# A transformer block with NVFP4 weights: the last output projection moved between the first two gate/up quads

### What is the reference?

```python
mod = (_silu(c) @ wmod).reshape(1, 6, 1, -1)
sa, ca, ga, sb, cb, gb = (mod[:, i] for i in range(6))
ga = (2 * (ga >= 0) - 1) * jnp.maximum(jnp.abs(ga), 0.25)    # gb likewise
h = _layernorm(x) * (1 + ca) + sa
q, k, v = split(h @ Wqkv + bqkv)
x = x + ga * (lightning_attn(q, k, v, slopes) @ Wout + bout)
h = _layernorm(x) * (1 + cb) + sb
gate, up = h @ dequant(Wg).T, h @ dequant(Wu).T
x = x + gb * ((gelu(gate) * up) @ dequant(Wd).T)
```

### What was edited?

- The output projection of chunk 15 leaves the middle of gate/up quad 0 and stands between quads 0 and 1. On VectorE its residual moves behind the z products of quad 0, followed by the normalisation of chunk 15; the LN2 transposes of chunk 15 move one product later in quad 1.
- In the last slot the scores stand ahead of the LN2 transposes of chunk 13, and the lo part of chunk 12's LN2 output moves behind the masking of the last slot's scores; the lo parts of chunks 13 to 15 move to quads 0 to 2.
- GpSimd's lo parts of parked units are called at the head of the next slot, and those of unit 4 behind the last slot.
- The copy of the second gate row stands ahead of the query and key tiles of slot 4.
- The reload of the parked units is split into two transfers with a semaphore each.

```diff
@@ sync
             sp.wait_ge(pre_out, 32 * GU)
+            sp.wait_ge(qk_mm, NU * 8)
+            sp.dma_start(wa[:, 0:GU_ELEMS], w0[:, 0:GU_ELEMS]).then_inc(pre_back[0], 16)
             sp.wait_ge(v_mm, NCH)
-            sp.dma_start(wa.rearrange("p (a n) -> p a n", a=2)[:, :, 0:GU_ELEMS],
-                         w0.rearrange("p (a n) -> p a n", a=2)).then_inc(pre_back, 16)
+            sp.dma_start(wa[:, W_HALF:W_HALF + GU_ELEMS], w0[:, GU_ELEMS:2 * GU_ELEMS]).then_inc(pre_back[1], 16)
@@ gpsimd, slot(n)
                     pre_sums(pre)
+                if not odd and 0 < pre <= GU:
+                    pre_lo(pre - 1)
                 if n > 1:
                     token_sums(n - 2)
...
                     ln2_rstd(n - 1)
-                if odd and 0 <= pre < GU:
-                    pre_lo(pre)
-                if n == NCH - 2:
-                    unit_lo(0, GU, wa)
...
-            ln2_rstd(NCH - 1)
@@ gpsimd, chunk
+                    if first and j == 0:
+                        unit_lo(0, GU, wa)
                     if first and j < 2:
                         token_sums(NCH - 2 + j)
+                    if first and j == 0:
+                        ln2_rstd(NCH - 1)
@@ scalar, slot(n)
                 att_hi(n)
+                if n == 4:
+                    mod_rows(1)
                 if n < NCH - 2:
                     for i in (range(0, 6), range(6, 8))[n % 2]:
                         qk_out(n // 2 + 1, i)
-                if n == 4:
-                    mod_rows(1)
@@ scalar, chunk
-                    if first and j < 2:
-                        modulate2(NCH - 2 + j)
+                    if first and j == 0:
+                        modulate2(NCH - 2)
                     act.wait_ge(m6_mm, s + 1)
                     nc.scalar.copy(B[2], B[1]).then_inc(v_copied, 1)
+                    if first and j == 1:
+                        modulate2(NCH - 1)
@@ vector, slot(n)
+                if n == NCH - 1:
+                    lo2(n - 3)
...
-                if n > 1:
+                if 1 < n < NCH - 2:
                     lo2(n - 2)
@@ vector, chunk
-                    if first and j in (1, 2):
+                    if first and j < 3:
                         lo2(NCH - 3 + j)
                     if first and j == 0:
-                        residual(NCH - 1)
                         pre_decode(UNITS - 1)
...
+                    if first and j == 0:
+                        residual(NCH - 1)
+                        k = links[0] - base
+                        ln2_normalise(NCH - 1)
                     for b in range(2):
                         dve.wait_ge(zhi_done, s * 2 + (b + 1))
...
-                    if first and j == 0:
-                        ln2_normalise(NCH - 1)
@@ tensor, slot(n)
-                if n > 1:
+                if 1 < n < NCH - 1:
...
                     ln2(n - 2)
...
                 scores(n)
+                if n == NCH - 1:
+                    ln2(n - 2)
@@ tensor, gate_up
                 if isinstance(s, int) and s == 0:
                     ln2(NCH - 2)
-                    out_proj(NCH - 1)
+                pe.wait_ge(q_copied, s + 1)
+                product(1, par, t, a, S2, T2).then_inc(m6_mm, 1)
                 if isinstance(s, int) and s == 1:
                     ln2(NCH - 1)
-                pe.wait_ge(q_copied, s + 1)
-                product(1, par, t, a, S2, T2).then_inc(m6_mm, 1)
@@ tensor, first quads
-            pe.wait_ge(pre_back, 16)
             for j in range(QUADS):
+                if j < 2:
+                    pe.wait_ge(pre_back[j], 16)
                 if j % 2 == 0:
                     pe.wait_ge(hlo_done[1], j // 2 * GC + GC)
                 gate_up(j, 0, j // 2, j % 2, start=(j == 0))
+                if j == 0:
+                    out_proj(NCH - 1)
```

More of the change, by code:

```diff
@@ L178, in adaln_block_kernel @@
         in_unit = [sem("in_unit0"), sem("in_unit1")]
-        pre_out, pre_back = sem("pre_out"), sem("pre_back")
+        pre_out, pre_back = sem("pre_out"), [sem("pre_back0"), sem("pre_back1")]
         out_done = sem("out_done")
```

### What did one profiled run look like?

One profiled execution on the slowest core, in us unless ns is written; L12 is line 12 of the kernel. 1 busy time (PEld: TensorE's weight loads), 2 busy tenths in 40 slices (PEclk: granted clock), 3 DMA queues, 4 the chain that ended last, 5 costly groups with the idle time before them and its releaser, 6 DMA issues.

```text
span 1229.7 us, 26696 instructions
## 1 busy us (share of the span) xinstructions
PE 1186.7 (97%) x10638; PEld 864.6 (70%) x10638; DVE 929.8 (76%) x1400; ACT 589.9 (48%) x1083; POOL 343.9 (28%) x399
## 2 busy tenths in 40 slices
PE   4889999999899999999999999999999999999998
PEld 3557666666777777777777777777777777777775
DVE  7878788877688768857885786688668857885555
ACT  5535456553555445444554554355445444544433
POOL 2322244443343114302520441044124303420000
PEclk9999999999999999999999999999999999999999
DMA  9310111113111001100110111011001100100001
GB/s 328 135 35 3 36 49 49 49 50 138 31 38 36 18 18 35 34 18 22 47 36 2 35 34 35 18 35 34 19 18 34 34 18 29 41 0 1 35 34 68
DMA packets 26655, 53.24 MB, mean 43 GB/s; under 512 B 2496, under 2 KB 4544, under 8 KB 26304
## 3 DMA queue, kind: packets, MB, share of 16 engines
q1 hardware_dynamic: 26560, 51.93, 12.6%
HBM read 44.06 MB, written 7.86 MB: 42 GB/s over the span
## 4 chain that ended last, share of the span: by engine, by line
PE 87%; DVE 8%; ACT 2%; POOL 1%; issue 1%; DMA 0%; SPq 0%; POOLq 0%; ACTq 0%; DVEq 0%
PE banks L1274 47%; PE banks L1088 12%; PE banks L1090 12%; PE banks L1089 12%; DVE mp L946 2%; PE banks L1080 1%; DVE ht L799 1%; DVE h L812 1%; PE banks L1213 1%; PE banks L1207 1%; DVE wa L806 0%; DVE stage L762 0%; PE banks L1075 0%; ACT banks L531 0%; DVE wb L832 0%
## 5 line engine op out<-in xcount | busy, mean ns | idle before, releaser
L1274 PE MATMUL banks<-h,wa 128*128 (+1 forms) x2688 | 300.7, 273 | 3.2 <-DVE mp L1036 3.2
L1274 PE MATMUL banks<-h,wb 128*128 (+1 forms) x2688 | 298.7, 273 | 0.4 <-issue 0.4
L1274 PEld LDWEIGHTS banks<-h,wa 128*128 128x128 f16 x2688 | 263.7, 98 | 41.5 <-DVE mp L1036 3.5
L1274 PEld LDWEIGHTS banks<-h,wb 128*128 128x128 f16 x2688 | 262.9, 98 | 38.0 <-issue 1.3
L1024 DVE TENSOR_TENSOR banks<-banks,mp 128x512 f32<-128x512 f32 x64 | 44.6, 697 | 166.0 <-ACT mp L686 166.0
L1040 DVE TENSOR_TENSOR mp<-mp 128x512 f16<-128x512 f32 x128 | 152.8, 1219 | 3.7 <-ACT mp L712 0.3
L444 POOL TENSOR_TENSOR wb<-ht,wb 128x896 f16<-128x896 f32 (+1 forms) x48 | 85.1, 1793 | 137.7 <-ACT wb L601 137.7
L695 ACT ACTIVATE mp<-banks 128x512 f32<-128x512 f32 x128 | 70.8, 596 | 100.7 <-DVE banks L1026 100.7
L1029 DVE SCALAR_TENSOR_TENSOR mp<-mp,banks 128x512 f32<-128x512 f32 x128 | 82.2, 683 | 46.4 <-ACT mp L695 46.4
L398 POOL TENSOR_TENSOR ht<-ht 128x256 f32<-128x256 f32 x28 | 20.3, 726 | 306.0 <-DVE ht L874 306.0
L1088 PE MATMUL banks<-wa 128*128 128x256 f16 (+1 forms) x320 | 97.3, 304 | 8.9 <-DVE wb L832 6.2
(11 more groups left out here) (165 smaller groups left out, 1832.2 us busy)
## 6 DMA issues: line engine op xcount, KB each, us to landing
stage<-codes SPq DMA_DIRECT2D x48, 256.0 KB
stage<-scales SPq DMA_DIRECT2D x48, 256.0 KB
h<-wmod SPq DMA_DIRECT2D x6, 1024.0 KB, 7.0
xs<-x SPq DMA_DIRECT2D x8, 512.0 KB, 7.9
out<-xs SPq DMA_DIRECT2D x16, 256.0 KB, 2.2
wa<-w SPq DMA_DIRECT2D x1, 3584.0 KB, 13.6
h<-wqkv SPq DMA_DIRECT2D x3, 1024.0 KB, 10.6
w<-wb SPq DMA_DIRECT2D x4, 448.0 KB, 2.9
```

The lines of the kernel that those rows point to most:

```text
L1274: ins = T_.matmul(out_, w[ws], h[hs], start=start and m == 0 and th == 0 and k == 0, stop=False, skip_group_check=True)
```

### How fast was the old version?

| | before |
|---|---|
| median of 3 runs | 1231.51 us (1227.66 to 1232.6) |
| profiled execution, its own time | 1231.51 us |
| profiled execution, span | 1229.7 us |
| TensorE busy | 1186.7 us (97%) |
| VectorE busy | 929.8 us (76%) |
| ScalarE busy | 589.9 us (48%) |
| GpSimd busy | 343.9 us (28%) |
| share of the chain that ended last: PE, DVE | 87%, 8% |

### What did the forecast say?

TensorE, busy almost without a break, was taken to bound the kernel, so only waits and slow stretches around the hand-over could be won back: 1.6 + 3.2 + 1.8 + 1.0 - 0.6 = 7.0 us, from 1231.5 to 1224.5 us, range 1221 to 1229.

### What happened to the run time?

New time over old: 0.9955, so close to no change.

The changed kernel takes 1226.31 us (median of 20 runs, 1221.32 to 1228.34), the kernel before 1231.58 us (20 runs, 1227.66 to 1233.21). The ratio is 0.9955 with a 95% interval of 0.9947 to 0.9964: 0.45% faster, or 5.3 us. The profiled execution took 1227.85 us with a span of 1226.0 us.

The account below looks back on a forecast made before the run.

Parts of the forecast that it names:

- the likelier side: Whole kernel: faster by over 0.5%, chance 0.57, against 0.39 for within 0.5% and 0.04 for slower by over 0.5%.
- the last slot: Last slot: TensorE's 1.6 us wait for chunk 13's normalised tokens vanishes, with scores ahead and unit 4's lo parts moved behind.
- The hand-over's size: Between the first two quads: 3.2 us wait for first z goes, 1.8 us of lower clock returns, 0.6 us wait appears.
- The clock: Right after the first-z wait: 24 products take 4.45 us at clock 0.62, against 2.62 us earlier; 1.8 us comes back.
- the second part of the reload of parked units: Reload of parked units: splitting it only takes away a risk, with no term in the sum.
- The gate row: Gate row copied by ScalarE: the 1.0 us wait goes, as the copy stands ahead of the slot's query and key tiles.
- The new wait: Quad 1: last transposes need residual, statistics and normalisation, about 3.2 us behind second z; TensorE arrives some 0.6 us early.
- The lo parts of the parked units: GpSimd's order: they move nowhere, since the end of one slot and the head of the next are the same place.
- The danger that it named: Hand-over: unit 5's decoding keeps first z late, last transposes wait the full 3.2 us at lowered clock; about 1234 us.

### Why was the prediction right on the time and wrong on two of its steps?

The forecast was 1224.5 us from a sum of 7.0 us; measured were 1226.31 us and 5.3 us, a gain of 0.45% (interval 0.36% to 0.53%), so just short of the 0.5% that was held the likelier side. Of the 1.8 us between forecast and result, 1.4 us lie in one term, the last slot.

**The main cause of the measured gain** is where TensorE makes the last output projection. Inside quad 0 its 2.9 us stood ahead of the products on which ScalarE's copy and the GELU chain of that quad hang; then TensorE ran out of products, waited 3.2 us for the first z, and worked on at a lower clock. Behind quad 0 the same 2.9 us fill the time in which the chain runs. From the pair of products that opens quad 0 to the first product of the first down projection TensorE takes 27.59 us before and 23.37 us after: 4.22 of the 5.3 us. With only the projection put back inside quad 0 the stretch took 27.40 us, the wait was 3.0 us and the kernel took 1229.23 us. VectorE's new order is needed beside it, as the last residual reads the projection: left ahead of the chain, it would hold the chain up until the projection is made.

**The hand-over's size was right, its reason was not.** The sum had 3.2 us of wait and 1.8 us of lower clock, less a new wait of 0.6 us: 4.4 us for the measured 4.22. The prediction put the wait down to VectorE, where the last residual and the decoding of unit 5 stood ahead of the GELU chain. The trace before already spoke against that: ScalarE's copy, which the chain needs, ended at 308.99 us (308.41 + 0.58), and VectorE began the chain at 309.43 us, so its own queue held the chain up by less than 0.5 us. With VectorE's new order and the projection still inside quad 0, VectorE stood idle for 3.71 us and the wait stayed. With both orders changed the chain starts 3.2 us sooner behind the opening pair (8.29 us in place of 11.49 us), where the prediction had some 4 us. That the size came out all the same is partly luck: the change moved both orders at once, so the term didn't depend on which of them was to blame.

**The clock.** In the kernel before, the wait of 3.2 us was followed by a mean granted clock of 0.62, between the two levels of 1.2 and 2.4 GHz; with the wait gone the clock is 1.00 behind the first z. In both runs that brought the wait back it fell again: to 0.63 over the next 24 products with the whole hand-over put back (4.34 us), and to 0.71 over the next 36 with the projection alone put back (5.76 us in place of 4.09 us). So counting the slow stretch as part of the wait's price was right, though the 2.62 us that the prediction set against 4.45 us belong to as many products of the same kind and not to the same ones. The Trainium skill, in "TensorE: Matmul & The Clock Gate", Part 1 (The HAM clock gate), names the same two levels and an idle array as what leads to the lower one; these traces agree, with 0.62 to 0.71 behind waits of 3.0 to 3.2 us and 1.00 without them.

**The last slot gave 0.2 us where the sum had 1.6 us.** This is the term that made the sum too large. The wait for the normalised tokens did vanish, but a stall of 1.23 us in TensorE's supply of instructions took its place. While the second part of the reload of parked units, which the prediction had put at nothing, and the next unit's codes and scales held the DMA engines (a share of 0.94 from 286 to 290 us), the packet of instructions that TensorE needed next started more than 3 us behind the start of slot 14's read-out. In the four traces with the stall TensorE went on 2.4 to 2.7 us after the start of that packet. Before the change the packet came as late (3.2 to 3.4 us), but TensorE waited for the tokens first and got to the product in question only 2.7 us or more after the packet, so nothing showed. With those transfers held back until the last slot's read-out was done, the packet started under 1 us behind the start of slot 14's read-out, the stall was gone, and the last slot (from that start to the pair that opens quad 0) took 8.54 us in place of 9.94 us, against 10.13 us before the change. With the old order put back in the last slots alone, the wait of 1.6 us was back, the stall was gone and the slot took 10.12 us. The prediction had read the wait's end but not what else would have been late at that moment. The Trainium skill, in "Runtime: NRT & Kernel Launch", section Instruction fetch mechanics, says that the sequencer fetches blocks of 16 KiB by a DMA queue of its own and that crossing into a new block is mostly hidden; the packet of 0.02 MB agrees with the size, and the 1.23 us is a place where it is not hidden. That the packet queued behind data packets in the engines themselves is the likely reading; the runs show only that it came late with those transfers there and on time without them.

**The gate row** was put at 1.0 us. The wait of 1.0 us went, and TensorE gained 1.15 us from the read-out of slot 4 to that of slot 5, of which 0.24 us were given back in the next slot; by the end of attention it was worth 0.85 us, as the run with only this copy put back shows (171.70 us in place of 170.85 us from the read-out of slot 4 to that of slot 15).

**The new wait** for the last chunk's tokens was put at 0.6 us and came to 0.2 us, and a wait of 0.2 us for z stayed beside it.

**The rest.** The lo parts of the parked units keep their place in GpSimd's order, as the prediction said. The danger that it named, unit 5's decoding keeping the first z late, did not come about: VectorE had finished the decoding and stood idle for 0.89 us until ScalarE's copy, which the chain needs, had ended.

### What carries over to other kernels?

When an engine waits for a chain on others, look for work of its own that stands ahead of the products that start this chain: moved behind them, the same work can fill the wait. Before the last engine in the chain is blamed, compare when its other input arrived. And a wait that is taken away may have hidden another latency at the same moment, here the fetch of instructions under a burst of data transfers; large transfers that are not urgent are better started where no such fetch falls due. Here holding them back took 1.4 us off the last slot and added nothing to the hand-over.

### What did the runs show of the hardware that was not expected?

- TensorE's instructions come by DMA and can be late: with the DMA share at 0.94 the packet of 0.02 MB started some 2.5 to 3.3 us later, measured from the same product, than with the share at 0.02, and TensorE stood 1.23 us. In four traces it went on 2.4 to 2.7 us after the packet's start.
- Up to the read-out of slot 1 all these kernels have the same code, and yet it started between 72.93 and 76.07 us in seven traces. From 60 to 70 us the granted clock lay between 0.78 and 0.93. This spread of 3 us is larger than three of the four effects studied here, so single spans were not compared, only stretches between landmarks.
- The length of one stretch repeats far better than the time of a run: the hand-over took 23.36 to 23.37 us from the opening pair of quad 0 to the first down projection in the four traces with the changed order of TensorE there, and 27.40 to 27.59 us in the three without it.
